# The second attention's head laid between retention's last units, and expert outputs stored four rows to a partition

**Profiler page.** The page is one execution under the profiler, slowest core; times in us unless marked ns, Lnnn a source line. Parts: engine busy times, 40 slices in busy tenths (PEclk is TensorE's granted clock), DMA queues, the critical chain, the costliest instruction groups (busy, mean ns, idle before and its releaser), DMA issues.

```text
span 769.6 us, 17828 instructions
## 1 busy us (share of the span) xinstructions
PE 661.0 (86%) x5568; PEld 517.8 (67%) x5568; DVE 537.4 (70%) x1568; ACT 480.1 (62%) x1034; POOL 354.7 (46%) x493
## 2 busy tenths in 40 slices
PE   5889898999899858899999998788989888889980
PEld 3455555557799847688888997645555555789980
DVE  3869788983655367988779777386888898364324
ACT  2577767645578625565765665567777764557762
POOL 6601031744676522656667677460103174457640
PEclk9899999967999969899999999989999997899995
DMA  8991000112233143012210220140000001123315
GB/s 281 400 335 53 2 2 1 33 54 99 67 89 91 39 126 93 19 38 57 57 35 22 56 56 2 60 188 1 2 1 2 5 29 51 47 67 91 90 38 164
DMA packets 38586, 56.64 MB, mean 74 GB/s; under 512 B 5952, under 2 KB 31424, under 8 KB 38048
## 3 DMA queue, kind: packets, MB, share of 16 engines
q1 hardware_dynamic: 33952, 45.67, 20.0%
q0 software_dynamic: 4544, 9.84, 3.8%
HBM read 36.22 MB, written 22.01 MB: 76 GB/s over the span
## 4 chain that ended last, share of the span: by engine, by line
PE 48%; DVE 22%; ACT 11%; issue 9%; POOL 5%; DMA 3%; SPq 1%; DVEq 1%; POOLq 0%; ACTq 0%
PE ps L1758 7%; DVE msp L785 7%; PE ps L1773 6%; ACT pt L1322 5%; PE ps L1563 5%; PE ps L1545 4%; PE ps L1850 4%; PE ps L1878 2%; PE ps L1491 2%; PE ps L1528 2%; POOL xs L650 2%; PE ps L1827 2%; ACT kp L1265 1%; DVE qm L852 1%; ACT qp L1265 1%
## 5 line engine op out<-in xcount | busy, mean ns | idle before, releaser
L1322 ACT ACTIVATE pt<-ps 128x1024 f32<-128x1024 f32 x128 | 131.2, 1025 | 66.8 <-PE ps L1545 65.9
L785 DVE TENSOR_REDUCE msp<-ps 128x4 f32<-128x1024 f32 x128 | 150.5, 1218 | 14.8 <-PE ps L1528 14.7
L1383 ACT ACTIVATE hid<-ps,ws 128x128 f32<-128x128 f32 x312 | 89.2, 369 | 27.3 <-PE ps L1758 26.8
L658 POOL DMA_INDIRECT os<-osb,xt x78 | 76.0, 974 | 49.1 <-DVE osb L1077 37.1
L650 POOL DMA_INDIRECT xs<-rows,sidx x64 | 62.9, 982 | 53.6 <-DVE sidx L1001 35.5
L1758 PE MATMUL ps<-hTe,ws 128*128 128x128 f32 x624 | 86.4, 284 | 0.0
L1773 PE MATMUL ps<-wpack,hid 128*128 x624 | 83.2, 276 | 2.5 <-issue 1.6
L1758 PEld LDWEIGHTS ps<-hTe,ws 128*128 128x128 f32 x624 | 79.6, 200 | 0.4 <-ACT hTe L1374 0.4
L1545 PE MATMUL ps<-qm,kp 32*128 32x256 f32 x512 | 65.6, 334 | 15.5 <-DVE qm L852 11.8
L1773 PEld LDWEIGHTS ps<-wpack,hid 128*128 128x128 f32 x624 | 76.1, 192 | 3.7 <-issue 3.5
L1563 PE MATMUL ps<-pt,vaug 128*32 128x256 f32 x1024 | 78.0, 428 | 0.0
(11 more groups left out here) (189 smaller groups left out, 1519.7 us busy)
## 6 DMA issues: line engine op xcount, KB each, us to landing
xs<-in_c_blank SPq DMA_DIRECT2D x1, 10872.0 KB, 44.9
wpack<-in_wmoe SPq DMA_DIRECT2D x2, 4112.0 KB, 13.5
xt<-xs SPq DMA_DIRECT2D x78, 72.0 KB, 1.9
swap<-qr SPq DMA_DIRECT2D x32, 128.0 KB, 2.3
swap<-kr SPq DMA_DIRECT2D x32, 128.0 KB, 2.3
rows<-os SPq DMA_DIRECT2D x20, 128.0 KB, 2.7
decay<-in_c_decay SPq DMA_DIRECT2D x1, 1536.0 KB, 11.5
os<-osb,xt POOLq DMA_INDIRECT x78, 2.2
```

Of the source, the lines that this page charges most:

```text
L658: e.indirect_dma_start(os_d, bass.IndirectOffsetOnAxis(ap=xt[:, k % XRING, D:D + 1].bitcast(U32), axis=0), osb[:, k % 8, :], None).then_in ...
L785: e.tensor_reduce(msp[:, s % 2, :, 64 * pr + AUG:64 * pr + AUG + 33:32].rearrange("p q j -> p j q"), ps[:, score_banks(2 * s + pr), :].rea ...
L1322: e.activation(pt[:, u % 4, :, :], ps[:, 2:4, :], ACT.Exp, scale=float(DK) ** -0.5).then_inc(f["pexp"].sem, 1)
L1383: e.activation(hid[:, t % 2, i, :], ps[:, t % 2, i * P:(i + 1) * P], ACT.Relu, bias=ws[:, k % 4, WB1 + i:WB1 + i + 1]).then_inc(m["hid"].s ...
```

**Timings so far.**

- device time, three runs: 768.79 us median (768.17 to 772.26)
- the profiled execution: 771.38 us, of it 769.6 us from first to last instruction
- PE, DVE, ACT, POOL busy: 86%, 70%, 62%, 46% of the span
- mean granted clock of TensorE: 0.934
- chain that ended last: PE 48%, DVE 22%, ACT 11%, issue 9%, POOL 5%, DMA 3%

**Computes.**

```python
x = x + 0.5 * ffn(layernorm(x))     # attention, then a mixture of experts
x = x + retention(layernorm(x))
x = x + 0.5 * ffn(layernorm(x))

def ffn(x):
    h = layernorm(x, ln1_g, ln1_b)
    q, k, v = split(h @ w_qkv + b_qkv)               # 16 heads of 8
    x = x + softmax(q k^T / sqrt(8)) v @ w_o + b_o
    h = layernorm(x, ln2_g, ln2_b)
    topv, topi = top_k(h @ gate_w + gate_b, 2)       # 8 experts, two per token
    gw = softmax(topv)
    return x + sum over the two of gw * (relu(h @ W1[e] + b1[e]) @ W2[e] + b2[e])

def retention(x):                                    # 8 heads, q and k of 64, v of 128
    q, k = rotary(x Wq), rotary(x Wk)
    o = (q k^T * 64**-0.5 * decay) (x Wv)            # causal
    o = groupnorm(o) per head * gn_weight + gn_bias
    return (o * silu(x Wg)) Wo
```

**Modification.**

**Head.** Chunk 4's head leaves its place in front of the second attention. Its parts are laid, by a new method `opened` on each engine, behind the units 8 to 19 of retention's last chunk: transposes at 8, queries at 9, keys at 10, value rows at 11, the strips of one group at each of 12 to 15 (queries copied by ACT, keys by DVE), first scores at 16, maxima at 16 and 17, rows of chunk 5 at 18, the transpose of the maxima at 19. Statistics of chunk 5 go to unit 4 on DVE and their power to unit 5 on POOL, and the load of the Exp table goes to the end of unit 7. The last output projection moves to banks 2 and 3, and with it the order of its heads. SBUF tensors are laid out in another order, with `qr` and `kr` split by sequence, so that attention's first tensors lie over what retention's second half no longer uses.

**Expert outputs.** `tok` now sends the outputs of a chunk to rows 4p + t (partition p, tile t of the chunk), so a partition's four rows of a chunk lie together. Both rounds gather a chunk by two DMAs (first and second output) of 256 KB with elements of 2 KB, into four separate buffers, and each product waits for its own DMA.

```diff
-    tok = np.arange(P)[:, None, None, None] + P * np.arange(NT) + 2 * copies[:, None, None] + copies[:, None]
+    tok = CT * np.arange(P)[:, None, None, None] + np.arange(NT) // CT * CH + np.arange(NT) % CT + 2 * copies[:, None, None] + copies[:, None]
...
+        SECOND_BANK = {HT: 7, Q: 6, K: 7, V: 6}
+        OPENED = {8: HT, 9: Q, 10: K, 11: V}
+        STRIP_AT, SCORES_AT = 12, 16
+        STRIP_BANK = (7, 6)
...
-        LAST_HEADS = ((0, 1, 2, 3), (4,), (5,), (6,))
+        LAST_HEADS = ((), ((0, (0, 1, 2, 3, 4)),), ((0, (5,)), (1, (0, 1, 2, 3, 4, 5))), ((0, (6,)), (1, (6,))))
...
+            def gather(e, rnd, c):
+
+                src = os_d[rnd * 2 * NTOK:(rnd + 1) * 2 * NTOK, :].rearrange("(k c p t) d -> p k c (t d)", k=2, p=P, t=CT)
+                for k in range(2):
+                    e.dma_start(got_rows(c)[:, k, :, :].rearrange("p t d -> p (t d)"), src[:, k, c, :]).then_inc(gathered[2 * c + k].sem, 16)
...
-                    if u == 3 and not after:
-                        PoolFfn.pre(e, NCH)
+                    if u in (3, 5) and not after:
+                        PoolFfn.pre(e, NCH + (u - 3) // 2)
...
+            def opened(e, n, u):                       # DVE
+
+                if u == 10:
+                    DveFfn.low_part(e, n, 0, True)
+                if u == 11:
+                    DveFfn.low_part(e, n, 1, True)
+                if STRIP_AT <= u < STRIP_AT + GA:
+                    g = u - STRIP_AT
+                    if g == 0:
+                        e.wait_ge(r["yT"].sem, r["yT"](2 * NCH - 2, HR))
+                    e.wait_ge(f["spread"].sem, f["spread"](n, 2 * g + 2))
+                    e.tensor_scalar(kp[:, n % 2, g, :], ps[:, STRIP_BANK[1], :], vec[:, BAUG + 1:BAUG + 2], None, ALU.add).then_inc(f["strip_k"].sem, 1)
+                if u in (SCORES_AT, SCORES_AT + 1):
+                    DveFfn.biggest(e, n, 0, u - SCORES_AT)
+                if u == SCORES_AT + 2:
+                    DveFfn.rows(e, n + 1)
...
+                    if u == 4 and not after:
+                        e.wait_ge(r["x_done"].sem, 2 * CB)
+                        DveFfn.stats(e, NCH + 1)
...
+            def opened(e, n, u):                       # ACT
+
+                if u == 8:
+                    ActFfn.head_t(e, n, True)
+                if u == 9:
+                    ActFfn.high_part(e, n, 0, True)
+                if u == 10:
+                    ActFfn.high_part(e, n, 1, True)
+                if u == 11:
+                    ActFfn.value_rows(e, n, True)
+                if STRIP_AT <= u < STRIP_AT + GA:
+                    ActFfn.strip(e, n, 2 * (u - STRIP_AT), 0, u - STRIP_AT, STRIP_BANK[0])
...
-                    if not after and u == 2 * HR + LAG - 1:
+                    if not after and u == HR - 1:
                         e.activation(wsum[:], mhalf[:, 0:2], ACT.Exp)
...
+            def opened(e, n, u):                       # PE
+
+                s = 2 * NCH - 1
+                slot = OPENED.get(u)
+                if slot == HT:
+                    e.wait_ge(r["vr"].sem, r["vr"](s, 3))
+                    PeFfn.head_t(e, n, True)
+                if slot == Q:
+                    e.wait_ge(r["vr"].sem, r["vr"](s, 4))
+                    e.wait_ge(f["hT"].sem, f["hT"](n, 1))
+                    PeFfn.query_key(e, n, 0, True)
+                if slot == K:
+                    PeFfn.query_key(e, n, 1, True)
+                if slot == V:
+                    e.wait_ge(f["low"].sem, f["low"](n, 1))
+                    PeFfn.value_rows(e, n, True)
+                if STRIP_AT <= u < STRIP_AT + GA:
+                    g = u - STRIP_AT
+                    if g == 0:
+                        e.wait_ge(picks.sem, picks(n // NCH, 7))
+                        e.wait_ge(f["low"].sem, f["low"](n, 2))
+                        e.wait_ge(f["vaug"].sem, f["vaug"](n, 1))
+                    for k in range(2):
+                        evacuated = (f["strip_q"], f["strip_k"])[k]
+                        if g:
+                            e.wait_ge(evacuated.sem, evacuated(n, g))
+                        PeFfn.spread(e, n, k, g, STRIP_BANK[k])
+                if u == SCORES_AT:
+                    e.wait_ge(r["sc"].sem, r["sc"](s - 1, 2 * HR))
+                    e.wait_ge(f["strip_q"].sem, f["strip_q"](n, GA))
+                    e.wait_ge(f["strip_k"].sem, f["strip_k"](n, GA))
+                    PeFfn.scores(e, n, 0)
+                if u == SCORES_AT + LAG - 1:
+                    e.wait_ge(r["x_done"].sem, s)
+                    PeFfn.maxima_t(e, n, 0)
```

More of the change, by code:

```diff
@@ L220, in build @@
         kp = sb("kp", [P, 2, GA, CH], F32R)
+        hT = sb("hT", [P, CH])
+        split = ExitStack()
+        rw_in = split.enter_context(nc.sbuf_tensor("rw_in", [P, 16, P], F32))
+        split.close()
+        hi = sb("hi", [P, 2, CH], F32R)
+        low = sb("low", [P, 2, CH], F32R)
         qm = sb("qm", [P, 2, SEQ], F32R)
@@ L426, in stage_of, with got_rows @@
             return max(i for i in range(len(PAGES)) if PAGE0[i] <= t)
[L428 to L440, removed]
+        def got_rows(c):
+            held = (rows[:].rearrange("p r k t d -> p (r k t d)"), xt[:].rearrange("p n d -> p (n d)"))[c // 2]
+            at = c % 2 * 2 * CT * DW
+            return held[:, at:at + 2 * CH].rearrange("p (k t d) -> p k t d", k=2, d=D)
         def scatter_done(e, n):
@@ L511, in steps @@
                     if c == 0 and u == 4:
-                        for i in range(12, NT):
-                            SpMoe.gather(e, i)
+                        SpMoe.gather(e, 0, 3)
                     for gap in range(2):
@@ L541, in _ @@
             SpMoe.experts(e, 0)
-            for i in range(12):
-                SpMoe.gather(e, i)
+            SpMoe.outputs_stored(e, 0)
+            for c in range(3):
+                SpMoe.gather(e, 0, c)
             start_ret(e, SpRet)
@@ L548, in _ @@
             SpMoe.experts(e, 1)
-            SpMoe.gather_all(e)
+            SpMoe.outputs_stored(e, 1)
+            for c in range(NCH):
+                SpMoe.gather(e, 1, c)
             for c in range(NCH):
@@ L1234, in steps @@
                         DveFfn.stats(e, NCH)
+                    if u == 4 and not after:
+                        e.wait_ge(r["x_done"].sem, 2 * CB)
+                        DveFfn.stats(e, NCH + 1)
                     if u == 5 and not after:
                         DveFfn.rows(e, NCH)
+                    if not after:
+                        DveFfn.opened(e, NCH, u)
         @block.vector
@@ L1798, in last_heads @@
                     e.wait_ge(r["yT"].sem, r["yT"](s, h + 1))
[L1799 to L1804 removed]
+                    last = e.matmul(ps[:, 2 + t, 0:D], yT[:, 1, h, t * P:(t + 1) * P], rwo[:, h, :], start=(h == 0), stop=(h == HR - 1))
+                if h == HR - 1 and t == 1:
+                    last.then_inc(r["wop"].sem, 1)
             @staticmethod
             def last_out(e):
[L1808 removed]
+                for t in range(2):
+                    PeRet.last_heads(e, t, (HR - 1,))
             @staticmethod
@@ L1911, in steps @@
                     if not after and u >= 2 * HR:
-                        PeRet.last_heads(e, LAST_HEADS[u - 2 * HR])
+                        for t, heads in LAST_HEADS[u - 2 * HR]:
+                            PeRet.last_heads(e, t, heads)
+                    if not after:
+                        PeFfn.opened(e, NCH, u)
         @block.tensor
```

98 lines of the change are left out of this document (42 added, 56 removed).

**Forecast.** No engine bounds the whole span; at the seam a serial chain of waits does. Seam 2.8, clock 1.7, end 1.9 and start 0.35 sum to 6.75 us off the 768.79 median: 762.0 us, range 757.5 to 768.5.

**Outcome.** Change in run time: -0.9%.

The changed kernel took **763.08 us**, the median of 20 runs (760.39 to 768.90), where the kernel before took 771.63 us in 20 runs on the same chip (767.46 to 773.56). The ratio is 0.991, with a 95% interval of 0.9895 to 0.9926: 6.9 us faster, 5.7 to 8.1 by the interval. The forecast was 762.0 and a gain of 6.75; the time and the direction came as forecast, but the gain is made up of other parts than the forecast's: the clock term of 1.7 us, a quarter of the forecast, did not come.

What follows compares the result with a forecast made beforehand.

Steps and rivals of the forecast that it cites:

- the clock term: Second attention, just behind its first masked query: TensorE's clock stays at 2.4 GHz instead of falling, 1.7 us gained.
- The seam: Between retention and second attention: 11.17 us of serial waits removed, 8.35 come back, 2.8 us gained.
- statistics at unit 4: Retention's last chunk: DVE's moved statistics of chunk 5 find no gap and delay PE's scores of unit 8, +1.27 us.
- `pre` at unit 5: Retention's last chunk: POOL's power for chunk 5 makes ACT's `oh` and PE's values of unit 7 later, +0.5 us.
- table load: End of unit 7: the Exp table's load holds up ACT's `oh` of unit 6, then PE's values of unit 8, +1.3 us.
- units 8 to 15 on PE: Inserted projections, value rows and strips make PE the bound: 20.5 us where there were 16.37, +4.1 us.
- tail: Behind unit 15: output projection heads done in one go, DVE shared by maxima and statistics, +1.2 us.
- rival (d): Units 9 to 15 pay for all insertions one after another: 17.5 us in place of 4.1, 775.4 us; chance 0.07.
- rival (a): Behind the seam: TensorE's clock falls anyway, 763.7 us; chance 0.25.
- The end: Last expert gather: earlier issue and 2 KB elements at 380 GB/s start ACT's scaling at 756.0, 1.9 us gained.
- Rival (b): Expert gathers: 512 B elements as fast as 2 KB, end gains 1.0 us and start nothing, 763.3 us; chance 0.10.
- The start: Between first experts and retention: fewer, larger gathers let statistics begin at 274.05 instead of 274.41, 0.35 us gained.

Runs made afterwards that it cites:

- pre_late: Changed kernel with POOL's `pre` of chunk 5 at unit 12 instead of 5; 759.80 us, ratio 0.9848 to the kernel before.
- seam_only: Changed kernel's new head order, banks and SBUF layout, but expert outputs stored and gathered as in the kernel before; 767.62 us, ratio 0.9949.
- elements_512: Changed kernel with expert outputs in their old DRAM rows, the same eight gather DMAs moving 512 B elements; 767.1 us, ratio 0.9951.
- control: Changed kernel run again unchanged, in the job of three follow-up kernels; 765.97 us, ratio 0.9929 to the kernel before.
- stats_late: Changed kernel with POOL's `pre` and DVE's statistics of chunk 5 both moved to unit 12; 760.36 us, ratio 0.9869.
- all_late: Changed kernel with `pre` and statistics of chunk 5 at unit 12 and the Exp table load behind unit 19; 761.06 us, ratio 0.9888.

**Why the prediction came out as it did.**

**The seam: 2.8 us forecast, 4.0 found.** From the scores of unit 8 to `qm` it is 4.11 us shorter, less 0.13 that the scores themselves are late. Term by term, with the removed part 11.35 us, since `qm` is 0.99 behind the head and not 1.17:

| | forecast | found | read from |
|---|---|---|---|
| statistics at unit 4 | 1.27 | 0.13 | scores of unit 8 |
| `pre` at unit 5 | 0.5 | 1.9 | values of unit 7, 2.77 for 0.86 |
| table load | 1.3 | 1.1 | values of unit 8, 5.74 for 2.74, less the 1.9 |
| units 8 to 15 on PE | 4.1 | 3.3 | 19.71 us for 16.37 |
| tail | 1.2 | 0.9 | values of unit 15 to the last head, 7.05 for 6.15 |

- The first two terms were right as a sum (1.75 against 2.0) and wrong in each. I had let the statistics' 1.27 us push everything behind them and POOL's 3.8 hide beneath that. In fact DVE absorbed the statistics (why, in the last section) and POOL was late by its own work.
- The table load cost about what was forecast: 1.1 in the changed kernel, 0.84 in `pre_late`, where it stands alone. The forecast overlooked that behind POOL's stop the clock can be low, and that PE is then nearly as late by itself.
- The fill was estimated at 20.5 us from unit 8 to unit 15 and took 19.71; PE was the bound, as forecast. The error is not in what was added: start to start, projections and value rows took 2.8 us and the strips 4.3, 7.1 together for 6.9. What was there already took the other 12.6, where the forecast kept its busy time of 13.68. That busy time holds ends that overlap with the next group once PE has no gaps. That PE was the bound rules out rival (d), the serial ring, whose 17.5 us would have shown here.
- `qm` was forecast at 503.6 and came at 502.30. The values of unit 8 were forecast at 474.6 and came at 474.55, by two errors that cancel (the first two rows).

**The clock: 1.7 us forecast, not found.** The step that failed is "I expect the clock to stay at 2.4 GHz". In the profiled execution the granted clock fell at about 505.8, 3.5 us behind `qm`, although PE had been busy 22.55 of 22.68 us until 494; before, it fell at about 511. From `qm` to the fourth transpose behind it, this execution took 18.17 us, and 17.10 before: rival (a), and worse. The size was right: with the clock at 1.00 the stretch took 15.47 us in `seam_only`, 1.6 less than before. What failed is that filling PE would keep the clock. It stayed in four of eleven profiled executions with the head moved, and differed between two of the same kernel. The forecast also missed the low stretch at unit 7 that its own insertion of `pre` brings. Over all runs, the mean granted clock was 0.937 for the kernel before (51 runs), 0.935 for `seam_only` and `elements_512`, 0.940 and 0.938 for the changed kernel and its control: the seam by itself did not raise it. The cause of the low stretch behind the seam stays open.

**The end: 1.9 us forecast, 1.1 found.** The mechanism is right: 2 KB elements moved 313 to 347 GB/s. The size is off, since I took 380 GB/s, nearer to the 4,112 B row, where the 512 B row would have been the better neighbour. Of the 1.1, about 0.9 is the elements' length and about 0.2 the order (by one profile), which I had at 1.0: by that, ACT had waited for the bytes more than for the issue. Rival (b) said that 512 B are as fast as 2 KB; the window of `elements_512`, 271 GB/s with the engines 0.98 busy, speaks against it. The Trainium skill, "DMA: Bandwidth & Descriptors", section Specifications, has line rate from 512 B on; the measurement here differs and decides.

**The start: 0.35 us forecast, not shown.** The segment is 7.73 us for 7.95. But with the old gathers `seam_only` had 7.28, less than any kernel with the 2 KB gathers (7.58 to 7.90), so a few tenths can't be told from the scatter.

**The sum.** The segments give 4.0 + 1.1 = 5.1 us, and 0.2 more if the start's difference is real; the runs give 6.9 (5.7 to 8.1), and the control 5.5 (0.9929 of 771.67). The forecast's 6.75 was near partly by luck: a seam 1.2 us too cautious made up for an end 0.8 too generous, and a clock term of 1.7 that isn't shown stood where the scatter of the clock now stands. That 762.0 is so near to 763.08 is luck too: the forecast started from the median of three runs, 768.79; from the 771.63 of all twenty it would have been 764.9. In this study totals and granted clock of single runs go together: over 155 runs, within each kernel, 0.001 of mean granted clock goes with 0.37 us (a least-squares slope; in the eight runs of the control alone there is none). The changed kernel's 20 runs had 0.940, 0.003 more than the kernel before in all its runs, and that difference goes with 1.1 us. Whether the kernel earns the higher clock, or had it by chance in this job, stays open; the control, at 0.938, speaks for chance. The same slope makes the excess of `pre_late` smaller than its ratio: its runs had 0.942 and the control's 0.938, 1.7 us of the 5.4 between their means. The seam gives 2.2 of the rest, and 1.5 is within the intervals.

**What to carry to other kernels.**

When a serial head is laid into a pipeline, look at each in-order engine for the place with idle time: the same `pre` cost 1.9 us at unit 5, where POOL's result was already the last to arrive, and nothing visible at unit 12, where PE was the bound. A stop of PE can have a second price, a stretch at the low clock behind it, and that can hide another cost, so take costs out together as well as one by one and look at the granted clock in each (0.24 us for the table load alone, 0.84 once POOL's stop and the low clock were gone). And for changes of a few microseconds compare segments between shared operations, and run the unchanged code beside any experiment on the clock: one profile with a high clock proves nothing.

**What the hardware showed that I had not expected.**

**DVE waits for POOL without a semaphore.** Rotation operations of DVE (128x512, two inputs in SBUF) around the moved statistics, in the kernel before:

```profile
460.73 1.22 DVE L1189 TENSOR_TENSOR swap<-swap,sin 128x512 f32<-128x512 f32 x1
...
462.91 1.23 DVE L1195 TENSOR_TENSOR qr<-qr,swap 128x512 f32<-128x512 f32 x1
```

and the same ones in the kernel after, POOL's products first, then DVE:

```profile
460.49 0.72 POOL L701 TENSOR_TENSOR yT<-on,sg 128x256 f32<-128x256 f32 x1
...
462.97 0.72 POOL L701 TENSOR_TENSOR yT<-on,sg 128x256 f32<-128x256 f32 x1
```

```profile
461.76 0.68 DVE L1200 TENSOR_TENSOR swap<-swap,sin 128x512 f32<-128x512 f32 x1
...
463.40 0.85 DVE L1206 TENSOR_TENSOR qr<-qr,swap 128x512 f32<-128x512 f32 x1
...
468.07 0.68 DVE L1206 TENSOR_TENSOR kr<-kr,swap 128x512 f32<-128x512 f32 x1
```

Before, the two started just behind POOL's `yT` (460.59, and 462.85) and took 1.22 and 1.23 us. After, shifted by the statistics, one misses `yT` and takes 0.68, the other meets only its end and takes 0.85: 0.9 us of stalls gone, which is why the statistics' 1.12 us cost only 0.13. `stats_late` and `all_late` confirm it: with the statistics moved away the two take 1.21 and 1.22 us again, and the way from `zl` to the scores is the old 22.42. From 300 to 480 us in both traces, all 142 such operations that did not start during a `yT` took 0.66 to 0.69 us, and all 26 that did took 0.76 to 1.23: about what was left of the `yT`, and then their own work, less some 0.1 us. The Trainium skill, "SBUF — State Buffer", section "SBUF: two separate sides", tells of a port pair shared by the two engines, which whoever starts first holds for its whole instruction; the trace agrees for `yT`. POOL's small operations (128x2 and 128x4) caused no such delay in these rows: the DVE operation at 468.07 starts 0.15 us into a POOL power of 1.01 us (467.92) and takes 0.68.

**The same code at another clock.** In the part ahead of the first gather, the same in all 13 profiled executions, the mean granted clock was 0.93 to 0.95, by which the time at half clock was about 27 to 38 us (an estimate), and the part's length 266.3 to 271.0 us. A total of one execution can't show an effect of a microsecond or two here.
